# Storing attention heads quad by quad, with a separate semaphore for the denominators

**Profiler page.** One profiled execution on the slowest core, in us unless ns is written; L12 is line 12 of the kernel. 1 busy time (PEld: TensorE's weight loads), 2 busy tenths in 40 slices (PEclk: granted clock), 3 DMA queues, 4 the chain that ended last, 5 costly groups with the idle time before them and its releaser, 6 DMA issues. The chain is left out here.

```text
span 1209.5 us, 23945 instructions
## 1 busy us (share of the span) xinstructions
PE 873.6 (72%) x7455; PEld 442.4 (37%) x7456; DVE 722.3 (60%) x1753; ACT 596.0 (49%) x1355; POOL 541.7 (45%) x706
## 2 busy tenths in 40 slices
PE   3467867866878768669686787889229999999900
PEld 1223323433334334333343333422116666666600
DVE  2566666866767767667676676742235555555455
ACT  1115645646646456455464554555015555555537
POOL 3103323553545435445455354455434555555661
PEclk9958988988989889798897887876559999999955
DMA  3434257254263352542625426111212222222295
GB/s 95 87 73 107 64 144 177 67 129 104 65 142 89 96 128 64 121 112 65 136 62 127 101 57 141 34 33 41 54 49 72 71 74 73 73 73 70 63 251 166
DMA packets 116059, 113.27 MB, mean 94 GB/s; under 512 B 23531, under 2 KB 101869, under 8 KB 112896
## 3 DMA queue, kind: packets, MB, share of 16 engines
q1 hardware_dynamic: 107520, 95.16, 34.1%
q0 software_dynamic: 8448, 16.93, 4.2%
HBM read 59.13 MB, written 52.63 MB: 92 GB/s over the span
## 5 line engine op out<-in xcount | busy, mean ns | idle before, releaser
L703 ACT ACTIVATE probs<-score 128x512 f32<-128x512 f32 x640 | 363.1, 598 | 342.4 <-PE score L517 338.1
L841 DVE TENSOR_REDUCE part_max<-maxs 128x8 f32<-128x1024 f32 x320 | 388.3, 1218 | 157.3 <-PE maxs L569 154.4
L447 POOL TENSOR_SCALAR_AFFINE_SELECT probs<-probs 128x512 f32<-128x512 f32 (+1 forms) x320 | 175.5, 549 | 408.6 <-ACT probs L703 405.1
L542 PE MATMUL maxs<-k_stack,q_stack 48*128 48x512 bf16 (+3 forms) x1024 | 225.3, 325 | 138.6 <-DVE part_max L841 107.3
L517 PE MATMUL score<-q_stack,k_stack 51*128 51x512 bf16 (+3 forms) x1024 | 257.3, 322 | 16.4 <-ACT probs L703 10.7
L594 PE MATMUL attn<-probs,v_aug 128*32 128x512 f32 (+3 forms) x2048 | 228.2, 523 | 4.9 <-DVE heads_out L855 2.8
L1092 POOL DMA_INDIRECT expert_results<-res,res_to x136 | 133.7, 983 | 120.9 <-DVE res_to L1221 101.5
L542 PEld LDWEIGHTS maxs<-k_stack,q_stack 48*128 48x128 bf16 x1024 | 72.3, 97 | 314.9 <-DVE part_max L841 159.0
L567 PE MATMUL maxs<-ahead,rows_of 64*128 64x256 bf16 (+1 forms) x640 | 158.8, 268 | 0.0
L465 POOL DMA_INDIRECT expert_rows<-image,row_i x128 | 127.7, 998 | 43.1 <-issue 29.0
L1128 PE MATMUL psH<-w,rowsT 128*128 x272 | 141.3, 601 | 4.9 <-ACT rowsT L1172 4.1
(11 more groups left out here) (153 smaller groups left out, 1027.7 us busy)
## 6 DMA issues: line engine op xcount, KB each, us to landing
parts_q<-q_parts SPq DMA_DIRECT2D x96, 128.0 KB, 2.4
parts_k<-k_parts SPq DMA_DIRECT2D x96, 128.0 KB, 3.0
q_stack<-parts_q SPq DMA_DIRECT2D x32, 384.0 KB, 6.1
k_stack<-parts_k SPq DMA_DIRECT2D x32, 384.0 KB, 6.2
rows<-expert_rows SPq DMA_DIRECT2D x136, 65.0 KB
ya<-expert_results SPq DMA_DIRECT2D x32, 256.0 KB, 5.4
heads<-heads_out SPq DMA_DIRECT2D x64, 72.0 KB
x<-_attn_hidden_states_dram SPq DMA_DIRECT2D x16, 256.0 KB, 3.0
```

Source lines behind the costliest of these rows:

```text
L447: pool.affine_select(out=blocks, in_=blocks, compare_op=ALU.is_ge, fill=0.0, base=0, pattern=pattern, channel_multiplier=-1).then_inc(s_tr ...
L542: pe.matmul(bank[:, c0:c0 + P * (i + 1)], qs[lo:lo + MAX_ROW, HP * g + pr, P * i:P * i + P], ks[lo:lo + MAX_ROW, HP * g + pr, 0:P * (i + 1 ...
L703: act.activation(probs[:, g % 2, k, :], score[:, k % 2], ACT.Exp).then_inc(s_exp, 1)
L841: dve.tensor_reduce(part_max[:, kind, :, at:at + 4], maxs[:, (g * MB + m) % 2].rearrange("p c (i t) -> p c i t", t=P), AX.X, ALU.max)\
```

**Timings so far.**

| | us |
|---|---|
| median of 3 runs | 1209.02 |
| lowest and highest | 1204.34, 1212.87 |
| the profiled execution, its own time | 1211.37 |
| its span | 1209.5 |

**Computes.**

```python
def layer(x):                                    # x: 16 x 512 x 128
    Q = (x @ Wq.T).reshape(b, t, h, d)           # h = 16, d = 8
    q_lat = einsum('bthd,hdl->bthl', Q, q_to_latent)
    logits = einsum('bthl,bsl->bhts', q_lat, x @ Wk_down.T) / sqrt(l)
    attn = softmax(where(causal, logits, -1e30))
    ctx = einsum('bhts,bsl->bhtl', attn, x @ Wv_down.T)
    heads = einsum('bhtl,hld->bthd', ctx, v_up)
    x = layernorm(x + heads.reshape(b, t, h * d) @ Wout.T)
    # experts: top 2 of 8, softmax of their logits, silu(x w1) * (x w3), then w2
    return layernorm(x + ffn(x))
```

**Change tried.** The head sums of a batch were stored by four transfers, each of the 9 used rows of one position in the quad for all four quads (72 KB each), after the last quad. They are now stored by four transfers of one quad each, all 128 partitions (256 KB each) with the 23 unused rows of each head, two of them in the batch's own step and two in the next. The array in memory has 32 rows a head in place of 9. Denominators and numerators have a semaphore each; the reciprocal waits for the denominators alone and stands at `(2, 2)` in place of `(1, 4)`; the product of the heads waits for the numerators and stands at `(3, 1)` in place of `(2, 4)`. `ScalarE`'s wait on the stored heads is as before.

```diff
-        heads_dram = [dram(f"heads_{i}", (H, D + 1, T)) for i in range(STACK)]
+        heads_dram = [dram(f"heads_{i}", (H, CT, T)) for i in range(STACK)]
...
+            def store_heads(b, g):
+
+                sp.wait_ge(s_oc, quad(b, g) + 1)
+                dst = heads_dram[b.buf][QUAD * g:QUAD * (g + 1)].rearrange("q c t -> (q c) t")
+                sp.dma_start(dst, heads_out[:, g]).then_inc(s_hd[b.buf], 16)
...
                 if prev.exists:
-
-                    sp.wait_ge(s_oc, quad(prev, QUADS - 1) + 1)
-                    dst = heads_dram[prev.buf].rearrange("(g q) r t -> q r g t", q=QUAD)
-                    for q in range(QUAD):
-                        sp.dma_start(dst[q], heads_out[CT * q:CT * q + D + 1]).then_inc(s_hd[prev.buf], 16)
+                    store_heads(prev, 2)
+                    store_heads(prev, 3)
                 if far.exists:
                     load_stack(far, 0)
                 if prev.exists:
                     sp.wait_ge(s_hd[prev.buf], QUAD * 16 * (prev.round + 1))
                     wait(sp, s_ht, prev.num)
                     sp.dma_start(denom[:], heads_dram[prev.buf][:, D, :].rearrange("h (c t) -> h c t", c=D))\
-                      .then_inc(s_nd[prev.buf], 16)
-                    sp.dma_start(numer[:], heads_dram[prev.buf][:, 0:D, :]).then_inc(s_nd[prev.buf], 16)
+                      .then_inc(s_den[prev.buf], 16)
+                    sp.dma_start(numer[:], heads_dram[prev.buf][:, 0:D, :]).then_inc(s_num[prev.buf], 16)
...
+                if b.exists:
+                    store_heads(b, 0)
+                    store_heads(b, 1)
                 if nxt.exists:
                     for p in range(PARTS):
                         sp.wait_ge((s_nm0, s_nm1, s_nmp)[p], nxt.num + 1)
...
-                        if (g, v) == ((2, 4) if b.exists else (3, 2)) and prev.exists:
+                        if (g, v) == ((3, 1) if b.exists else (3, 2)) and prev.exists:
 
                             wait_apart(pool, s_rl[prev.buf], 16 * (prev.round + 1), s_passed_pool)
-                            wait_apart(pool, s_nd[prev.buf], 2 * 16 * (prev.round + 1), s_passed_pool)
+                            wait_apart(pool, s_num[prev.buf], 16 * (prev.round + 1), s_passed_pool)
...
-                        if (g, m) == ((1, 4) if b.exists else (2, 2)) and prev.exists:
-
-                            dve.wait_ge(s_nd[prev.buf], 2 * 16 * (prev.round + 1))
+                        if (g, m) == (2, 2) and prev.exists:
+
+                            dve.wait_ge(s_den[prev.buf], 16 * (prev.round + 1))
                             dve.reciprocal(rden[:], denom[:]).then_inc(s_rd, 1)
```

More of the change, by code:

```diff
@@ L246, in build @@
         s_hd = sems("heads_stored", STACK)
-        s_nd = sems("numer_denom_loaded", STACK)
+        s_den = sems("denominators_loaded", STACK)
+        s_num = sems("numerators_loaded", STACK)
         s_rd = sem("recip_made")
```

**Estimate beforehand.** No engine bounds the batches; SyncE's queue up to k_stack does. Shorter store issue and waiting, less padded bytes, net 1 to 1.5 us over 14 to 15 batches, about 18 us: 1191 us, 8 in 10 between 1160 and 1213.

**After the run.** New time over old: 0.9875, so faster.

| | before | after |
|---|---|---|
| median, us | 1210.07 (4 runs) | 1192.01 (4 runs) |
| lowest and highest, us | 1204.34, 1212.87 | 1190.19, 1194.16 |
| profiled execution, its own time; its span, us | 1211.37; 1209.5 | 1193.19; 1191.4 |
| mean granted TensorE clock | 0.850 | 0.856 |

The ratio after to before is 0.9875, with a 95% interval of 0.9839 to 0.9911: 1.25% faster.

A forecast was written before the change was run, and what follows sets the result against it.

The forecast's parts named there:

- a batch takes 49.7 us: Where the change acts, sixteen batches take about 49.7 us each, bounded by no engine; all stop together each time.
- the wait at the reciprocal moves and does not vanish: VectorE's 6.0 us stop a batch goes; TensorE comes about 6 us earlier and waits for k_stack instead.
- the gain is what the queue's chain gets shorter: SyncE's queue, parts of q to stack of k: net 1 to 1.5 us a batch, about 18 us.
- The terms of that sum: Per batch in SyncE's queue: savings from fewer stores and less waiting, against padded bytes; net 1 to 1.5 us.
- 1.4 us from two stores in place of four: SyncE's queue: four head stores took 2.82 us; two in their place save about 1.4.
- a part of 1.2 us of waiting: SyncE's queue: issued later, the denominators lose part of their 1.2 us of waiting.
- 1 us for padded bytes: Late stores grow from 288 to 512 KB while DMA engines are at 1.00; 0.22 MB costs about 1 us.
- the step that named the number of issues: SyncE's queue: two head stores issued in place of four (2.82 us) save about 1.4 us.
- The strongest way to the other side: Padded stores delay k_stack and the rows of maxima, costing 1 us a batch: 1224 us; slower by over 1%: 0.11.

The follow-up runs named there:

- second comparison: The changed kernel unaltered, run once more beside the kernel before on another chip: 1201.22 us against 1212.56, ratio 0.9927.

**Why the prediction was right, and which of its steps were not.**

The prediction was 1191 us, faster, and 1192.01 us was measured (1210.07 before). Its frame held; of the terms of its sum several were mis-sized, and that the total came within 1 us of the time is in part luck. A second comparison gave 0.9927 of before in place of 0.9875, some 6 us more. That a batch takes 49.7 us was a little high: the mean of 13 batches is 48.81.

**That the wait at the reciprocal moves and does not vanish: right.** The prediction said that without the 6.0 us at the reciprocal TensorE would reach quad 3 earlier and wait for k_stack there. It did: 83.9 us of waiting for numerators and denominators in 14 batches became 95.2 us of waiting for k_stack. The kernel before with only the reciprocal and the product moved later shows that this part of the change gains nothing: it took 1219.2 us, 1.0103 of before, with 1.5 us of waiting left at the reciprocal and 113.3 us for k_stack. The 84 us that the wait seemed to hold were never to be had, since the last wait of the stage was another's.

**That the gain is what the queue's chain gets shorter: right, 1.40 us a batch where 1 to 1.5 was said.** The stretch from the first store of q's parts to the load of k_stack fell from 17.91 to 16.51 us and the batch from 48.81 to 47.41 us; what lies outside is 30.90 us in both (31.09 in a second profile of the changed kernel). That this chain sets the batch is the main cause of the 18 us: over the 15 batch steps from the first to the last row of maxima, which run from 74.2 to 796.3 us before and from 73.1 to 777.7 after, 17.5 us fall away, 1.17 each. The stores make it: with the new stores alone, and the reciprocal and the product at their old places, the stretch is 16.54 us and the kernel took 1185.01 us. Lengthening the stretch by doubling the two late stores brought the kernel back to 1215.39 us.

**The terms of that sum: mis-sized, and their errors cancelled, which was luck.** The prediction took 1.4 us from two stores in place of four and a part of 1.2 us of waiting, and put 1 us for padded bytes against it. From q's parts to the denominators 2.95 us were saved (10.47 to 7.52): the stores' issues fell from 2.9 to 1.2 us, and the issues for the stack of q from 2.1 to 0.9 us, a term that the prediction did not have. Of the waiting nothing went in sum: ahead of the denominators it fell from 1.35 to 0.73 us, and ahead of the stack of q it grew from 0.12 to 0.71. Against the saving, k's parts landed 1.45 us later after their last issue (2.13 to 3.58). That is not the padding: narrow stores without it, half of them a step earlier, have 3.59. Why they land later is open.

**What makes the saving: the step that named the number of issues failed.** With narrow stores and still four late issues, but half of the bytes sent a step earlier, the kernel took 1197.14 us, 0.9872 of before, where the kernel with the same places and all stores late took 1.0103; the stretch fell from 18.45 to 16.83 us. The four issues took 1.7 us on average in place of 2.9 though their number was the same. The early departure of half of the stored rows is enough for the gain; fewer issues and 128 partitions are not needed for it.

**The strongest way to the other side, that padded stores cost more than the queue saves: it did not come to that.** Late bytes do cost: doubling the two late stores added 0.52 MB a batch and 1.49 us, and the kernel was slower than before (1.0044). The prediction's 1 us for 0.22 MB would be 0.6 us at that rate, an estimate. The kernel with narrow stores, without padding but with two more late issues, was not faster (0.9872 against 0.9875 and 0.9927).

**What the prediction did not see: the later places cost time.** With the reciprocal and the product back at their old places and the new stores kept, the kernel takes 1185.01 us, 0.9813 of before, 7 us less than the full change. With the old stores the same move to the later places made the kernel slower too (1.0103). Why is not shown. One reading is the clock. In the 3 us after k_stack arrives the granted clock was 0.51 in the changed kernel and 0.95 with the old places: when TensorE has stood still ahead of k_stack, it resumes at the lower of its two levels (1.2 of 2.4 GHz), and the time outside the queue's stretch is 30.90 and 30.37 us; with the stop at the old place the slow microseconds pass while k_stack is still on its way. The Trainium skill, page "TensorE: Matmul & The Clock Gate", section "Part 1: The HAM clock gate (the "warmup" mystery)", has an idle array at 1.2 GHz and a busy one at 2.4; by that rule, the trace agrees, with first products of 0.60 and 0.39 us. But with the old stores the same move took the granted clock there from 1.00 to 0.50 and left the time outside the stretch as it was on average (30.90 and 30.87 us). There the queue's stretch grew instead, by 0.54 us, as scatters to expert_rows fell among k's stores (2.1 a batch, none before); that the scatters do it was argued from their times, and with the new stores the stretch did not grow by the move (16.54 and 16.51 us). Each reading fits one pair of kernels.

**What to carry to other kernels.**

A wait with 84 us beside it is worth only what separates it from the next wait of the stage: before moving the waiting instruction, look at what arrives just then although the engines have stood still, as k_stack did with 0.61 us of waiting. Where a queue of transfers sets the pace, take bytes out of the stretch that leads to the last arrival, by sending what is ready in an earlier step; that was worth 1.4 us a batch here in the wide form, and in the narrow form 1.6 us of the stretch and 1.1 of the batch. And if a stop can't be removed, try it at both waits: moved from the earlier one to the later it cost time with either form of the stores (0.9813 against 0.9875 and 0.9927 of before, and 1.0103 against 1), though why was not settled.

**What the runs showed that was not expected.**

- The same issue of SyncE took longer behind more stores: the two issues for the stack of q took 2.04 us behind 288 KB of narrow stores, mostly 1.5 behind 1 MB of doubled wide ones, and mostly 0.78 to 0.8 behind 144 KB of narrow or 512 KB of wide ones. Time in the issue column is thus not all cost of issuing.
- In most batches four narrow stores of 36 KB took 1.6 us to issue and four of 72 KB 2.8, but two wide ones took 1.1 us with 256 KB each and with 512 KB each alike. The Trainium skill, page "DMA: Bandwidth & Descriptors", section "Why a DMA increments its semaphore by 16 and not by 1", spreads a transfer over as many of the 16 DMA engines, at most, as divide its slowest dimension, so 9 rows over nine and 128 over all; no run here isolates what that does.
- Moving one load of 256 KB behind k_stack took 0.81 us off its way but 0.32 us came back elsewhere in the batch; the load of k_stack then took 6.7 us to land in place of 6.3.
